# Eight filler matmuls instead of 14 ahead of a projection, none between its halves, and an input half issued ahead of a bias row

### What is the reference?

```python
# one decoder layer; x is 4 x 256 x 256, ctx is 4 x 256 x 64, all float32
qkv = x @ w_qkv.T + b_qkv                  # the projection of this case
q, k, v = split(qkv, 3)                    # 16 heads of 16
q, k = rope(q, pos), rope(k, pos)
attn = softmax(causal(q @ k.T / 4))
x = layernorm(x + (attn @ v) @ w_out.T + b_out)
x = layernorm(x + gat(gat(ctx, adj=x), adj=x))      # two graph attention layers, 8 heads
x = layernorm(x + moe(x))                  # 16 experts of width 176, top 4, and a shared one of 704
```

### What was edited?

The opening fillers go from 14 to 8, the two between the halves of the projection go, and the transfer of `xT[1]` is issued before that of the bias row. Constants that nothing else uses go from the source.

```diff
-WARM_START, WARM_LOAD, WARM_FOLD, WARM_ROPE, WARM_NORM, WARM_UNIT, WARM_SUMS = 14, 2, 3, 1, 2, 1, 1
+WARM_START, WARM_UNIT = 8, 1
...
             sp.dma_start(xT_sb[:, 0, :], xT[:, 0, :]).then_inc(S["x0_loaded"], 16)
+            sp.dma_start(xT_sb[:, 1, :], xT[:, 1, :]).then_inc(S["x1_loaded"], 16)
             sp.dma_start(rows_sb[:], rows[:, 0:QK]).then_inc(S["rows_loaded"], 16)
-            sp.dma_start(xT_sb[:, 1, :], xT[:, 1, :]).then_inc(S["x1_loaded"], 16)
...
                         pe.matmul(PS[:, t, :], ones2[:], row2[:], start=False, stop=True,
                                   skip_group_check=True).then_inc(S["proj_ps"], 1)
-                if k == 0:
-                    keep_warm(WARM_LOAD, 7)
```

### What does the profiler show before the change?

The page is one execution under the profiler, slowest core; times in us unless marked ns, Lnnn a source line. Parts: engine busy times, 40 slices in busy tenths (PEclk is TensorE's granted clock), DMA queues, the critical chain, the costliest instruction groups (busy, mean ns, idle before and its releaser), DMA issues.

```text
span 112.0 us, 2074 instructions; the slowest of 8 cores (111.1 to 112.0 us)
## 1 busy us (share of the span) xinstructions
PE 103.9 (93%) x769; PEld 76.0 (68%) x773; DVE 75.1 (67%) x205; ACT 64.4 (58%) x156; POOL 15.5 (14%) x29
## 2 busy tenths in 40 slices
PE   7999999999999899799899999999999999999950
PEld 2343676777776658466775475666999999999830
DVE  2202999756944798999668876489997597752222
ACT  3330464575785999996659941389665367016210
POOL 7000293037530202000000001020000000000000
PEclk9999999999999999999999999999999999999999
DMA  2999669999999989960000000000000000000001
GB/s 48 206 260 278 202 146 395 267 269 320 314 325 352 337 315 331 293 225 20 6 0 0 0 0 0 0 0 3 6 0 0 0 0 0 6 0 0 0 0 47
DMA packets 4095, 13.92 MB, mean 124 GB/s; under 512 B 821, under 2 KB 2229, under 8 KB 3958
## 3 DMA queue, kind: packets, MB, share of 16 engines
q1 hardware_dynamic: 3798, 13.27, 38.7%
q10 hardware_dynamic: 288, 0.52, 2.1%
HBM read 13.66 MB, written 0.13 MB: 123 GB/s over the span
## 4 chain that ended last, share of the span: by engine, by line
PE 61%; DVE 22%; ACT 11%; issue 3%; POOL 0%; DVEq 0%; ACTq 0%
PE PS L966 13%; PE PS L982 11%; PE PS L558 6%; ACT work L400 5%; PE PS L717 3%; PE PS L975 3%; ACT work L391 3%; PE PS L567 2%; DVE work L1020 2%; PE PS L672 2%; DVE negm L1052 2%; PE PS L707 2%; PE PS L655 2%; PE PS L603 1%; PE PS L680 1%
## 5 line engine op out<-in xcount | busy, mean ns | idle before, releaser
L966 PE MATMUL PS<-w,spare 128*128 128x352 f32 x96 | 18.4, 338 | 0.2 <-DVE w L1088 0.2
L966 PEld LDWEIGHTS PS<-w,spare 128*128 128x128 f32 x96 | 15.7, 189 | 0.8 <-issue 0.4
L558 PE MATMUL PS<-const-bfloat16-1.0 128*128 128x512 bf16 x41 | 13.6, 463 | 0.9 <-PEq L1426 0.8
L982 PE MATMUL PS<-probs,work 128*128 128x256 f32 (+1 forms) x56 | 13.3, 381 | 0.0
L400 ACT ACTIVATE work<-work,gmin 128x256 f32<-128x256 f32 x24 | 12.0, 511 | 0.2
L982 PEld LDWEIGHTS PS<-probs,work 128*128 128x128 f32 (+1 forms) x56 | 10.2, 190 | 1.4 <-issue 0.3
L1318 DVE SCALAR_TENSOR_TENSOR qk<-gy,comb,PS 128x176 f32<-128x176 f32 x20 | 7.0, 392 | 5.9 <-PE PS L966 5.9
L391 ACT ACTIVATE work<-PS,self 128x256 f32<-128x256 f32 x24 | 9.2, 493 | 2.5 <-PE PS L634 2.5
L1131 DVE CUSTOM_DVE_ANT_0 work<-work,mk 128x256 f32<-128x256 f32 x24 | 9.0, 419 | 1.4 <-ACT work L391 1.4
L558 PEld LDWEIGHTS PS<-const-bfloat16-1.0 128*128 128x128 bf16 x45 | 4.9, 114 | 6.6 <-issue 4.7
L538 ACT ACTIVATE gy<-PS 128x352 f32<-128x352 f32 x10 | 4.6, 462 | 7.8 <-PE PS L966 7.8
(11 more groups left out here) (198 smaller groups left out, 191.1 us busy)
## 6 DMA issues: line engine op xcount, KB each, us to landing
probs<-in_wdown SPq DMA_DIRECT2D x1, 3584.0 KB, 15.2
wg_sb<-in_wgate SPq DMA_DIRECT2D x2, 1760.0 KB, 14.7
wu_sb<-in_wup SPq DMA_DIRECT2D x2, 1760.0 KB, 19.6
wqkv_sb<-in_wqkv ACTq DMA_DIRECT2D x2, 256.0 KB, 4.4
gw<-in_gatw SPq DMA_DIRECT2D x1, 371.0 KB, 6.8
xT_sb<-in_xT SPq DMA_DIRECT2D x2, 128.0 KB, 4.4
wqkv_sb<-in_wqkv SPq DMA_DIRECT2D x1, 256.0 KB, 6.3
x<-in_bvo SPq DMA_DIRECT2D x1, 256.0 KB, 7.0
```

The costliest lines, as they stand in the source:

```text
L558: pe.matmul(PS[:, bank, 0:cols], warm[:, 0:P], warm[:, 0:cols], start=True, stop=True, skip_group_check=True)
L966: mm = pe.matmul(PS[:, bank + c % 2, 0:CH], a, b, start=(n == 0), stop=(n == len(terms) - 1))
L982: mm = pe.matmul(PS[:, 4, 0:D], hidT[0:n, i, :], wd_sb[0:n, i, :], start=False, stop=(i == NHT - 1), skip_group_check=True)
```

### How long did it take before?

| | before |
|---|---|
| median of 3 (us) | 113.9 (113.41 to 114.15) |
| profiled execution: span, slowest core (us) | 112.0 |
| spans of the 8 cores (us) | 111.1 to 112.0 |
| TensorE matmuls busy | 103.9 us, 93% |
| VectorE busy | 75.1 us, 67% |
| ScalarE busy | 64.4 us, 58% |
| all fillers in the kernel | 41, 13.6 us busy |

### What was predicted before the run?

TensorE was taken to bound the kernel where the change acts. Core 6 saves 1.7 us, cores with late weights 0.5 to 0.8; about 1.2 us reaches the end, giving 112.7 us, range 111.9 to 114.4.

### Faster or slower?

New time over old: 1.0092, so slower.

| | before | after |
|---|---|---|
| median of 7 (us) | 113.89 | 114.87 (114.35 to 116.0) |
| ratio after / before | | 1.0092, 95% interval 1.0066 to 1.0118 |
| profiled execution: span of the slowest core | 112.0 | 112.6 |
| spans of its 8 cores | 111.1 to 112.0 | 110.3 to 112.6 |
| TensorE busy on that core | 103.9 | 104.3 |

The account below looks back on a forecast made before the run.

Parts of the forecast that it names:

- If the clock still rises at 6.8: Projection half 0, core 6: 2.4 us at half speed do 1.2 of its 1.72 us, ending at 7.3 instead of 8.61.
- The prediction's sum: Opening and projection on core 6: 1.7 us saved at half 1's start; about 1.2 us expected at the kernel's end.
- the strongest way to the other side: Idle stretch between filler 8 and data delays the clock's rise; projection takes twice its 2.6 us on one core, near 115.3.
- Saves 0.5 to 0.8 us: Core like core 4, weights landing near 6.0: saves only middle fillers and a little wait, 0.5 to 0.8 us.
- The fillers did pace the slowest core before: Opening on core 6: fillers run to 6.89 us, while first input half and weights land at 4.3 and 4.4.
- the projection did start 1.7 us earlier: Projection on core 6: half 0 starts at 4.4 us, half 1 at 7.3 instead of 9.04, 1.7 us saved.
- the bias row had slack: Transfers at the opening: the bias row can be issued after the second input half without harm; no size given.
- the delay passed to the end whole: After the rotary products: all later work hangs on them, so the saving reaches the end nearly whole, about 1.2 us.
- The order of the transfers matters little: Input transfers at the opening: the second half needs to be there only by about 7 us.

### Why was the prediction wrong?

The prediction was 112.7 us, range 111.9 to 114.4; the kernel took 114.87 us against 113.89, so the time moved the other way and left the range.

**Main cause.** TensorE's clock starts at half speed and rises only after some microseconds of work (at about 4.6 to 6.8 us in the kernel before, with the first filler at 0.82). Eight fillers end at 4.3 us; the first weights landed at 3.9 to 5.1 us in the profiled execution. On cores that had to wait 0.69 to 0.79 us with the clock not yet risen, it rose at about 8.9 to 10.4 us, and three projection matmuls took 4.6 to 5.35 us in place of 2.58. On the slowest core this costs 2.70 us, more than the 1.73 us of earlier start and 0.43 us of dropped fillers. With the opening fillers put back to 14 and the rest of the change kept, 1 of 28 undisturbed core spans (mean granted clock over 0.96) was at 112.2 us or more, against 22 of 56; with nothing but the cut to 8 in the old kernel it was 8 of 24; with idle time forced in place of the six fillers, 23 of 36. The cut of the opening fillers is the cause; neither the order of the transfers nor the middle fillers is needed for it.

That the idle time and not the mere count does it rests on the forced idle time and on the single cores. In the eight profiled executions of all kernels, 64 cores, the first rise came later than about 6.8 us on seven, and all seven had waited 0.69 us or more behind eight fillers at half speed. A core with the same eight slow fillers and no wait had it at about 6.8 us. Four cores with such a wait (0.78 to 1.62 us) ran at full speed right after it, so a wait makes a late rise likely, not certain. The kernel with three more fillers behind the wait did not separate the two by its counts: 6 of 22 spans at 112.2 us or more, against 6 of 28 with eleven fillers ahead of the wait.

The Trainium skill, TensorE: Matmul & The Clock Gate, What's actually happening, says that the default state is throttled and activity releases the throttle, and that the chip's watch on activity is not reset when a kernel starts. The traces agree: 14 fillers of one program, started within 0.01 us of each other on eight cores, took from 5.00 to 6.07 us.

**"If the clock still rises at 6.8" failed.** The prediction's sum, a saving of 1.2 us, took the rise as an event at a fixed time, at which the new order of work merely finds other work. It depends on what TensorE did before: the idle time was part of the change. On the slowest core it came at about 10.3 us and not at 6.8, and half speed cost 2.70 us where the sum had 1.2. The prediction named this as the strongest way to the other side, with 2.6 us more on one core, and priced it at 115.3 us, near the 114.87 measured, but it gave slower by over 1% a chance of 0.15. The measured 0.9% falls within 1%, which had 0.37.

**One core was used for eight.** The sum was made for core 6, the slowest before, with its data at 4.4 us. The time is that of the slowest core, and the change altered which one that is. In the two profiled executions core 0 went from 111.7 to 110.3 us, core 4 from 111.5 to 112.6. With 22 of 56 spans at 112.2 us or more, an estimate from these shares gives (34/56)^8 = 2% for an execution without such a core; all seven executions had one at 112.6 us or more. Their slowest spans have a median of 113.1 us, 1.1 over the 112.0 of the profiled execution before, which is about the measured 0.98 us.

**"Saves 0.5 to 0.8 us" on a core with late weights failed** for the same reason: a late core is the one with the longest wait behind filler 8.

**A second form was not thought of.** In 10 of the 22 spans at 112.2 us or more the mean granted clock was 0.974 to 0.985, by an estimate 3.4 to 5.8 us of the span recorded at half speed, which a late first rise does not leave in the record. In three of the seven executions of the changed kernel, the one with the median time among them, the slowest core was such a one. Without them the slowest spans would have a median of 112.6 us in place of 113.1, so about 0.6 us of the loss goes with the late first rise and 0.5 with this form (an estimate from the spans).

Where a kept trace has such a value without forced idle time, the fall comes behind the projection: cores waited 1.32, 1.37 and 1.62 us for the value weights, the recorded clock fell to 0.50, and the eight value matmul entries took 3.57 to 3.65 us in place of 1.99. These were cores of three kernels: fourteen fillers, three fillers behind the wait, and the old kernel cut to eight. An earlier end of the projection makes this wait longer: up to 1.96 us in the profiled changed kernel, up to 0.98 in the one before. With forced idle time the fall came at the opening instead: three cores idled 2.01 to 2.25 us after the rise, and the clock was at half from 7 to 10.5 us on one of them. Which of the two the ten spans had is not shown, since none of them was profiled, and for the six at 0.974 to 0.978 no undisturbed core of any profile reads alike.

**What held.** The fillers did pace the slowest core before, the projection did start 1.7 us earlier, the bias row had slack on the slowest core (split by 7.2 us, used at 10.38), and the delay passed to the end whole: 0.54 us at the first rotary product, 0.6 us at the end of the span.

**"The order of the transfers matters little" stays open in part.** The second weights landed 4.8 to 6.4 us after their issue with the new order and 3.8 to 5.6 with the old one; two cores waited about 1.5 us for them, and still ended at 111.1 and 111.7 us. Over all profiled executions the mean was 5.4 us with the new order (40 cores) and 5.0 with the old (24). The order was not run alone.

### What carries over to other kernels?

Fillers in front of late data do two jobs: they bring the clock up and they keep TensorE busy until the slowest core's data are there. Size them by the latest landing over all cores and executions, not by the first or the slowest core's; a filler too many costs 0.2 to 0.4 us, while an idle stretch of 0.76 us before the rise cost 2.7 on one core. An earlier end of one stage can also lengthen the wait for the next stage's data, and a clock that has risen can fall in it. Where the time is that of the slowest of eight cores, look at how a change moves the spread of the spans, not only at the core that was slowest before.

### What did the runs show of the hardware that was not expected?

- The recorded granted clock is 1.00 during the half-speed opening (three float32 matmuls in 5.28 us) and 0.50 in a later fall. Before the first rise, only durations tell the level.
- A risen clock fell after 1.32 to 1.62 us (waiting for the value weights, three cores) and 2.01 to 2.25 us (forced, three cores) of idle time, and stayed at half for about 3 us or more with TensorE busy. In other cores waits of 1.32 to 1.96 us passed without visible harm to the next matmuls.
- The first rise can come while TensorE waits: four cores ran eight fillers wholly at half speed, waited 0.78 to 1.62 us, and ran the next matmuls at full speed.
- The time of the rise differs by over 2 us between cores that run the same program and start within 0.01 us of each other.
